# One 8 MB transfer in place of two of 4 MB for the first half of the value matrix's first turn

## The chip, the cores and the metric

The kernel runs on one core of one Trainium2 chip. The metric is the device time of one execution in microseconds (us), over several runs; lower is better. One more execution was taken by the hardware profiler, and all rows below come from that one.

## The reference, cut to what matters

The input is one image of 16 channels of 64 x 64 pixels in float32. Four stages follow one another: a blur-based restyling (`_L0_conv_ref`), a two-level window attention (`_L1_conv_ref`), two 3 x 3 convolutions with a residual (`_L2_conv_ref`), and the same two-level attention with other weights (`_L3_conv_ref`). The two attention stages hold nearly all the bytes. What they compute, cut to the products with large weights:

```python
pw = _attn(fl, Wqk_p, PDH)                    # Wqk_p 1024 x 2048
pv = _heads(fl @ Wv_p)                        # Wv_p  1024 x 1024
...
pf = _merge(pf) @ Wout_p                      # Wout_p 1024 x 1024
...
ww = _attn(_ln(pl, pln_g, pln_b), Wqk_w, WDH) # Wqk_w 1024 x 2048
...
wv = _heads(_ln(xw, wn_g, wn_b) @ Wv_w)       # Wv_w  16384 x 1024, the value matrix, 64 MB
...
wf = _merge(wf) @ Wout_w                      # Wout_w 1024 x 16384, 64 MB
```

All weights are float32 and each is used once, so each has to come from HBM once in an execution.

## The kernel before, in words

The weights of an attention stage (a layer L = 0, 1) are cut into slots of 1 MB (128 partitions x 2048 float32). A layer reads 152 slots in order: slots 0 to 7 are Wqk_p, 8 to 11 Wv_p, 12 to 19 Wqk_w, 20 to 23 Wout_p, 24 to 87 Wv_w (four turns of 16 slots) and 88 to 151 Wout_w (four more turns). On the chip there are two places for them: `ring`, 16 slots in two halves of 8, and `extra`, 4 slots. Slots 0 to 3 and 20 to 23 go to `extra`; slots 4 to 19 and all turns go to `ring`.

SyncE (SP) issues every load, in an order written out by hand, and all of them go through one DMA queue. TensorE (PE) adds 1 to the semaphore `slots_used` after the last matmul of each slot, and SP waits on that count before it issues the load that overwrites the slots. For a layer the order at its start is:

- `load_end(L, 0)` (L251): slots 0 to 3 into `extra`, 4 MB.
- `load_half(L, -1, 0)` and `load_half(L, -1, 1)` (L262): slots 4 to 11 and 12 to 19 into the two halves of `ring`, 8 MB each.
- after 4 used slots, `load_end(L, 1)`: slots 20 to 23 into `extra`, 4 MB.
- after 8 used slots, the first 4 slots of Wv_w into the first quarter of `ring`, 4 MB.
- after 12 used slots, the next 4 slots of Wv_w into the second quarter, 4 MB.
- after 20 used slots, the second half of the first turn, 8 MB.
- then a loop with one 8 MB load each time that a half of the ring has been used.

TensorE waits in `half_there` for a whole half: `half_landed[b]` rises by 16 with each transfer that has landed, and the first turn's first half waits for both 4 MB transfers. TensorE's own order in a layer is the projections of Wqk_p (L407) and Wv_p (L416), turns (L316), the window scores' projection (L424), small attention work, Wout_p (L473), then the value turns (L489) and the output turns (L515). Layer 0 is followed by the convolutions (L537 and on), and the output's last half comes in pieces (`ring<-last`).

Of the kernel before, what the change touches and what calls it, by code (L numbers as in the profile page):

```python
# [33 lines left out]
SLOT = 2048  # L34
QUARTER = 4
HALF = 8
# [18 lines left out]
N_HALVES = (TURN + N_VW + N_OUTW) // HALF  # L55
# [5 lines left out]
def piece_at(n):  # L61

    at = sum(4 * (c1 - c0) * (h1 - h0) for c0, c1, h0, h1 in LAST_PIECES[:n])
    c0, c1, h0, h1 = LAST_PIECES[n]
    return at, at + 4 * (c1 - c0) * (h1 - h0)
# [52 lines left out]
def build(nc, images, blurs, const, const_low, window_gains, small, l2w, ends, halves, last, out, windows_last):  # L118
    with ExitStack() as ctx:
        def sb(name, *shape):  # L120
            return ctx.enter_context(nc.sbuf_tensor(name, list(shape), F32))

        def sem(name):
            return ctx.enter_context(nc.semaphore(name))


        ring = sb("ring", P, TURN * SLOT)
# [53 lines left out]
        half_landed = [sem(f"half_landed{b}") for b in range(2)]  # L181
        slots_used = sem("slots_used")
# [49 lines left out]
        def used(L, s):  # L232

            return L * PER_LAYER + s
# [10 lines left out]
        @block.sync  # L245
        def _(sp):
            sp.dma_start(l0_in[:, :, :], images).then_inc(images_landed, 16)
            sp.dma_start(cst[:, 0:C_WIDE], blurs).then_inc(blurs_landed, 16)

            def load_end(L, n):  # L250
                sp.dma_start(extra[:, :], ends[2 * L + n]).then_inc(extra_landed, 16)  # L251

            def load_small():
                sp.dma_start(area[0][:, :], window_gains).then_inc(gains_landed, 16)
                sp.dma_start(area[1][0:2 * N_SMALL, 0:P], small).then_inc(small_landed, 16)
                sp.dma_start(cst[:, C_WIDE:C_LOW], const).then_inc(const_landed, 16)
                sp.dma_start(cst[0:LOW, C_LOW:], const_low).then_inc(const_landed, 16)
                sp.dma_start(l2[:, :], l2w).then_inc(l2_landed, 16)

            def load_half(L, t, b, lo=0, hi=HALF):  # L260

                sp.dma_start(ring[:, (b * HALF + lo) * SLOT:(b * HALF + hi) * SLOT],  # L262
                             halves[t * 2 + (L * N_HALVES + 2 + b)][:, lo * SLOT:hi * SLOT]).then_inc(half_landed[b], 16)

            for L in range(2):
                load_end(L, 0)
                if L == 0:
                    load_small()
                if L:
                    sp.wait_ge(slots_used, used(L, -HALF))  # L270
                load_half(L, -1, 0)
                if L:
                    sp.wait_ge(slots_used, used(L, 0))
                else:
                    sp.wait_ge(image_turned, 1)
                load_half(L, -1, 1)
                sp.wait_ge(slots_used, used(L, QUARTER))
                load_end(L, 1)

                sp.wait_ge(slots_used, used(L, 2 * QUARTER))  # L280
                load_half(L, 0, 0, 0, QUARTER)
                sp.wait_ge(slots_used, used(L, 3 * QUARTER))
                load_half(L, 0, 0, QUARTER, HALF)
                sp.wait_ge(slots_used, used(L, 5 * QUARTER))
                load_half(L, 0, 1)
                with sp.Fori(1, 2 * TURNS - L) as t:
                    for b in range(2):
                        sp.wait_ge(slots_used, t * TURN + (used(L, S_VW) + b * HALF - HALF))
                        load_half(L, t, b)

            t = 2 * TURNS - 1
            sp.wait_ge(slots_used, used(1, S_VW) + t * TURN - HALF)
            load_half(1, t, 0)
            for n, landed in enumerate(last_landed):
                lo, hi = piece_at(n)
                sp.wait_ge(slots_used, used(1, S_VW) + t * TURN - HALF + (hi + SLOT - 1) // SLOT)
                sp.dma_start(ring[:, HALF * SLOT + lo:HALF * SLOT + hi], last[:, lo:hi]).then_inc(landed, 16)

            sp.wait_ge(rows_copied, 2)
            for wy in range(2):  # L300
                sp.dma_start(out[wy], out_rows[wy * WIN:wy * WIN + LAST, :]).then_inc(rows_stored, 16)
            sp.wait_ge(wide_copied, 1)
            sp.dma_start(windows_last[:, 0:WIDE], area[5][:, 0:WIDE]).then_inc(rows_stored, 16)
            sp.wait_ge(last_copied, 1)
            sp.dma_start(windows_last[:, WIDE:BANK], area[5][:, WIDE:BANK]).then_inc(last_stored, 16)
            sp.wait_ge(last_stored, 16)
            sp.wait_ge(rows_stored, 16 * 3)
# [3 lines left out]
        def _(pe):  # L311
# [5 lines left out]

            def half_there(L, t, b):

                fills = (N_HALVES // 2 + 1, N_HALVES // 2)[b]  # L320
                before = 1 if t is None else (3, 2)[b]
                pe.wait_ge(half_landed[b], (0 if t is None else t) * 16 + 16 * (L * fills + before))

            def first_there(L, s):
                if s in (0, S_VW - QUARTER):
                    pe.wait_ge(extra_landed, 16 * (2 * L + (2 if s else 1)))
                elif s in (QUARTER, QUARTER + HALF):
                    half_there(L, None, s // HALF)
# [46 lines left out]
            for L in range(2):  # L375
# [81 lines left out]
                for h in range(HEADS):  # L457
                    b, h2, hh, a = h % 2, h // 2, h // 4, h % 4 // 2
# [22 lines left out]
                with pe.Fori(0, TURNS) as i:  # L481
                    for k in range(TURN):
                        if k % HALF == 0:
                            pe.wait_ge(staged, i * 2 + (2 * TURNS * L + k // 8 + 1))
                            half_there(L, i, k // HALF)
                        w = slot_of(S_VW + k).rearrange("p (j n) -> p j n", j=4)
                        for j in range(4):
                            at = k % 8 * 8 + j // 2 * 4
                            m = mm(bank[0][32 * j:32 * j + 4, :], stage[:, k // 8, at:at + 4], w[:, j], start=False, stop=False)  # L489
                        m.then_inc(slots_used, 1)  # L490
# [18 lines left out]
                def group(i, g):  # L509
                    for h in range(GROUP):  # L510
                        if h == 0:
                            half_there(L, i + TURNS, g)
                        w = slot_of(S_OUTW + g * GROUP + h).rearrange("p (j n) -> p j n", j=4)
                        for j in range(4):
                            m = mm(bank[6 + g][32 * j:32 * j + 32, :], wf_t[:, h, :], w[:, j],  # L515
                                   start=(h == 0), stop=(h == GROUP - 1))
                        m.then_inc(slots_used, 1)
                    return m
# [491 lines left out]
```

## Time and profile before

| what | value |
|---|---|
| time, median of 3 runs | 749.94 us (749.78 to 750.79) |
| time of the profiled execution | 749.65 us |
| its span, first to last instruction | 747.8 us |
| mean granted TensorE clock | 0.772 of 2.4 GHz |
| bytes moved by DMA | 320.57 MB, mean 429 GB/s |
| TensorE matmul, VectorE, ScalarE busy | 434.6, 91.2, 38.2 us |
| loads `ring<-halves` of 8 MB / of 4 MB | 33 / 4 |

The span is what the trace shows; the profiled execution's time is 1.85 us longer and holds the start and the end outside it. The span is cut into engines' busy time, and a chain of waits is followed back from the last instruction. For a DMA the trace shows when SP issued it, and how long after that its last part landed. A transfer is spread over 16 DMA engines; each of them writes a 4-byte completion record when its share is through, and 16 such records make a transfer complete.

### The profile page before, as it was taken

The numbers are of one execution on the slowest core, as the hardware profiler recorded it, in microseconds if no ns is written. First come the engines' busy times: TensorE is split into PE (matmuls) and PEld (weight loads), VectorE is DVE, ScalarE is ACT, GpSimd is POOL, SyncE is SP. The second block draws the span as 40 slices with busy tenths as digits, with TensorE's granted clock in tenths as the row PEclk, the third lists the DMA queues.
The fourth block names the chain that finished last, engine by engine and source line by source line (L and its number), as shares of the span: only waits on it lengthen the run. The fifth ranks groups of instructions, "written<-read, shape, count | busy, mean of one in ns | idle before, by whom it ended". The sixth has DMA issues, their size and how long they took to land.

```text
span 747.8 us, 6863 instructions
## 1 busy us (share of the span) xinstructions
PE 434.6 (58%) x3011; PEld 128.6 (17%) x3011; DVE 91.2 (12%) x254; ACT 38.2 (5%) x80; POOL 9.3 (1%) x21
## 2 busy tenths in 40 slices
PE   5698944445445455455586988544544464454457
PEld 5333200000001111111122332000000021111113
DVE  4756100000002000000005171000000020000000
ACT  2111100000000000000001010000000000000000
POOL 2100000000000000000001000000000000000000
PEclk9589877767777776776788999777777787777779
DMA  9999999999999999999999999999999999999997
GB/s 392 446 397 444 441 449 410 435 445 424 435 431 446 414 436 438 449 417 428 429 447 435 410 436 441 428 442 438 431 424 445 431 429 435 438 428 428 445 408 324
DMA packets 7928, 320.57 MB, mean 429 GB/s; under 512 B 1049, under 2 KB 1585, under 8 KB 2153
## 3 DMA queue, kind: packets, MB, share of 16 engines
q1 hardware_dynamic: 7913, 320.35, 99.3%
q8 instruction: 12, 0.20, 0.1%
q14 instruction: 3, 0.02, 0.0%
HBM read 319.86 MB, written 0.49 MB: 428 GB/s over the span
## 4 chain that ended last, share of the span: by engine, by line
DMA 64%; PE 31%; DVE 3%; ACT 1%; issue 1%; SPq 0%; DVEq 0%; ACTq 0%
DMA ring<-halves 60%; PE bank L489 10%; PE bank L515 9%; PE bank L407 4%; DMA ring<-last 4%; PE bank L424 2%; PE bank L416 2%; PE bank L539 1%; PE bank L387 0%; PE bank L334 0%; PE bank L316 0%; DMA cst<-blurs 0%; DVE ring L722 0%; PE bank L378 0%; PE bank L537 0%
## 5 line engine op out<-in xcount | busy, mean ns | idle before, releaser
L489 PE MATMUL bank<-ring,stage 128*4 128x512 f32 x1024 | 141.9, 717 | 143.5 <-DMA ring<-halves 143.5
L515 PE MATMUL bank<-ring,wf_t 128*32 128x512 f32 x960 | 137.7, 738 | 125.7 <-DMA ring<-halves 125.7
L489 PEld LDWEIGHTS bank<-ring,stage 128*4 128x4 f32 x1024 | 27.2, 97 | 258.0 <-DMA ring<-halves 157.3
L515 PEld LDWEIGHTS bank<-ring,wf_t 128*32 128x32 f32 x960 | 33.4, 133 | 219.7 <-DMA ring<-halves 129.0
L935 DVE TENSOR_TENSOR image<-bank,image 128x32 f32 (+1 forms) x30 | 5.1, 193 | 275.9 <-PE bank L316 275.9
L900 DVE COPY wv_t<-bank 128x32 f32<-128x32 f32 x2 | 0.4, 192 | 290.1 <-PE bank L316 290.1
L316 PE MATMUL bank<-ident,area 128*128 128x128 f32 (+1 forms) x117 | 18.3, 284 | 14.5 <-ACT area L656 11.1
L656 ACT COPY area<-bank 128x512 f32<-128x512 f32 x15 | 8.8, 585 | 279.6 <-PE bank L515 279.6
L407 PE MATMUL bank<-extra,area 128*64 128x512 f32 x64 | 19.3, 771 | 1.9 <-DVE area L809 1.9
L473 PE MATMUL bank<-extra,area 128*64 128x512 f32 x64 | 18.5, 743 | 1.8 <-DVE area L874 1.8
L316 PEld LDWEIGHTS bank<-ident,area 128*128 128x128 f32 (+1 forms) x117 | 12.5, 141 | 34.0 <-ACT area L656 23.8
L644 ACT COPY stage<-area 128x64 f32 x16 | 3.9, 242 | 221.3 <-PE bank L489 207.2
L424 PE MATMUL bank<-ring,pooled_n 128*32 128x512 f32 x128 | 14.6, 595 | 0.0
L850 DVE SCALAR_TENSOR_TENSOR conv_p<-v_pad,vec,conv_p 128x636 f32<-128x636 f32 x16 | 14.1, 880 | 0.4
L407 PE MATMUL bank<-ring,area 128*64 128x512 f32 x64 | 14.1, 592 | 0.0
L416 PE MATMUL bank<-ring,area 128*64 128x512 f32 x64 | 14.1, 592 | 0.0
L559 PE MATMUL bank<-ring,wf_t 128*32 128x384 f32 (+1 forms) x128 | 8.0, 382 | 1.6 <-DMA ring<-last 1.6
L407 PEld LDWEIGHTS bank<-extra,area 128*64 128x64 f32 x64 | 5.5, 176 | 14.9 <-issue 12.0
L473 PEld LDWEIGHTS bank<-extra,area 128*64 128x64 f32 x64 | 5.4, 168 | 13.4 <-issue 11.3
L690 POOL TENSOR_TENSOR area<-area,vec 128x512 f32<-128x512 f32 x2 | 2.1, 1042 | 393.9 <-DVE area L784 393.9
L334 PE MATMUL bank<-cst,ring 128*128 128x128 f32 x16 | 3.6, 418 | 4.7 <-DMA cst<-blurs 4.7
L387 PE MATMUL bank<-area,ones 128*128 128x512 f32 x4 | 3.7, 1034 | 4.3 <-ACT area L610 4.3
(202 smaller groups left out, 206.5 us busy)
## 6 DMA issues: line engine op xcount, KB each, us to landing
extra<-ends SPq DMA_DIRECT2D x4, 4096.0 KB, 17.0
ring<-halves SPq DMA_DIRECT2D x4, 4096.0 KB, 21.3
ring<-last SPq DMA_DIRECT2D x1, 3072.0 KB, 21.3
ring<-last SPq DMA_DIRECT2D x2, 1536.0 KB, 24.6
ring<-last SPq DMA_DIRECT2D x1, 1024.0 KB, 27.6
ring<-last SPq DMA_DIRECT2D x1, 768.0 KB, 28.7
ring<-halves SPq DMA_DIRECT2D x33, 29.5
ring<-images SPq DMA_DIRECT2D x1, 512.0 KB, 3.5
```

The costliest lines, as they stand in the source:

```text
L316: return mm(dst, src, ident[0:rows, 0:rows], start=True, stop=True, is_transpose=True)
L407: m = mm(bank[4 + m2][b * 64:b * 64 + 64, :], fl[:, s - S_QKP, :], w[:, m2, b], start=(s == S_QKP), stop=(s == S_VP - 1))
L416: m = mm(bank[6][b * 64:b * 64 + 64, :], fl[:, kt, :], w[:, t, b], start=(kt == 0), stop=(kt == KT - 1))
L424: m = mm(bank[7][32 * j:32 * j + 32, :], pooled_n[:, s - S_QKW, :], w[:, j * BANK:(j + 1) * BANK], start=(s == S_QKW), stop=(s == S_OUTP - 1))
L473: m = mm(bank[4][f * 64:f * 64 + 64, :], a3(8, TOK)[:, h, :], w[:, t, f], start=(h == 0), stop=(h == HEADS - 1))
L489: m = mm(bank[0][32 * j:32 * j + 4, :], stage[:, k // 8, at:at + 4], w[:, j], start=False, stop=False)
L515: m = mm(bank[6 + g][32 * j:32 * j + 32, :], wf_t[:, h, :], w[:, j], start=(h == 0), stop=(h == GROUP - 1))
L539: mm(dst[0:32, :], taps_edge[:, n, dy, 0, :], rows(dy, -1), start=False, stop=False)
L559: m = mm(dst, wf_t[:, h, :], w[:, h - h0, j], start=(h == 0 and c0 == 0), stop=(h == HEADS - 1))
L656: sc.copy(area[4 + g][:, :], bank[6 + g][:, :]).then_inc(group_copied, 1)
L850: then(v.scalar_tensor_tensor(conv_p[:, 0:159, 0:4], src, wt, conv_p[:, 0:159, 0:4], ALU.mult, ALU.add))
L935: m = v.tensor_tensor(dst, grp[:, 2 * wy:2 * wy + 2], dst, ALU.add)
```

## The change

`load_half` loses its parameters for a part of a half. At the start of each layer the load issued after 8 used slots goes away, and the load issued after 12 used slots covers all 8 slots of the half in one transfer of 8 MB. `half_there` counts one fill less for the first half. Nothing else differs, and TensorE's order is the same.

```diff
-            def load_half(L, t, b, lo=0, hi=HALF):
-
-                sp.dma_start(ring[:, (b * HALF + lo) * SLOT:(b * HALF + hi) * SLOT],
-                             halves[t * 2 + (L * N_HALVES + 2 + b)][:, lo * SLOT:hi * SLOT]).then_inc(half_landed[b], 16)
+            def load_half(L, t, b):
+
+                sp.dma_start(ring[:, b * HALF * SLOT:(b + 1) * HALF * SLOT], halves[t * 2 + (L * N_HALVES + 2 + b)]).then_inc(half_landed[b], 16)
...
                 sp.wait_ge(slots_used, used(L, QUARTER))
                 load_end(L, 1)
 
-                sp.wait_ge(slots_used, used(L, 2 * QUARTER))
-                load_half(L, 0, 0, 0, QUARTER)
                 sp.wait_ge(slots_used, used(L, 3 * QUARTER))
-                load_half(L, 0, 0, QUARTER, HALF)
+                load_half(L, 0, 0)
                 sp.wait_ge(slots_used, used(L, 5 * QUARTER))
                 load_half(L, 0, 1)
...
             def half_there(L, t, b):
 
-                fills = (N_HALVES // 2 + 1, N_HALVES // 2)[b]
-                before = 1 if t is None else (3, 2)[b]
-                pe.wait_ge(half_landed[b], (0 if t is None else t) * 16 + 16 * (L * fills + before))
+                before = 1 if t is None else 2
+                pe.wait_ge(half_landed[b], (0 if t is None else t) * 16 + 16 * (L * (N_HALVES // 2) + before))
```

## Rows read from the trace of the kernel before

**Rows 1.** The page: the DMA queue that carries the loads, and the chain's shares.

```profile
q1 hardware_dynamic: 7913, 320.35, 99.3%
...
DMA 64%; PE 31%; DVE 3%; ACT 1%; issue 1%; SPq 0%; DVEq 0%; ACTq 0%
```

**Rows 2.** The chain in order of time: start, length, what; projection of Wqk_p, both layers.

```profile
36.21 16.90 PE bank L407 x64
...
409.80 16.13 PE bank L407 x64
```

**Rows 3.** Timeline of SyncE's issues: start, length, line, what.

```profile
0.81 0.39 SPq L247 DMA_DIRECT2D ring<-images  x1
...
60.02 0.33 SPq L262 DMA_DIRECT2D ring<-halves  x1
...
419.11 0.33 SPq L251 DMA_DIRECT2D extra<-ends  x1
...
432.84 0.33 SPq L262 DMA_DIRECT2D ring<-halves  x1
...
745.89 0.36 SPq L305 DMA_DIRECT2D windows_last<-area  x1
```

**Rows 4.** DMA issues at 419.11, 425.97, 432.84 and 442.35; us to landing last.

```profile
extra<-ends SPq DMA_DIRECT2D x1, 4096.0 KB, 14.8
...
ring<-halves SPq DMA_DIRECT2D x1, 4096.0 KB, 17.7
...
ring<-halves SPq DMA_DIRECT2D x1, 4096.0 KB, 20.5
...
ring<-halves SPq DMA_DIRECT2D x1, 31.2
```

**Rows 5.** The same of layer 0: issued at 46.28, 53.15, 60.02, 69.53.

```profile
extra<-ends SPq DMA_DIRECT2D x1, 4096.0 KB, 19.2
...
ring<-halves SPq DMA_DIRECT2D x1, 4096.0 KB, 22.1
...
ring<-halves SPq DMA_DIRECT2D x1, 4096.0 KB, 25.0
...
ring<-halves SPq DMA_DIRECT2D x1, 34.8
```

**Rows 6.** DMA packets of 431.1:431.6, 432.7:433.5 and 432.7:432.84; under 512 B: completion records.

```profile
DMA packets 18, 0.33 MB, mean 655 GB/s; under 512 B 8, under 2 KB 8, under 8 KB 8
...
DMA packets 18, 0.33 MB, mean 410 GB/s; under 512 B 8, under 2 KB 8, under 8 KB 8
...
DMA packets 8, 0.16 MB, mean 1170 GB/s; under 512 B 3, under 2 KB 3, under 8 KB 3
```

**Rows 7.** DMA packets of layer 0's stretch 61.1:63.3.

```profile
DMA packets 27, 0.88 MB, mean 402 GB/s; under 512 B 0, under 2 KB 0, under 8 KB 0
```

**Rows 8.** DMA of 0:3: busy tenths in 40 slices of 0.075 us, first load's landing.

```profile
DMA  0000000000000000000000008906196354163929
...
ring<-images SPq DMA_DIRECT2D x1, 512.0 KB, 3.5
```

**Rows 9.** Windows behind the last store's issue: stretch, engines' busy time, PEclk, DMA share, GB/s.

```profile
745.90:746.70 0.80, 0.00 (x0) 0.00 (x0) 0.00 (x0) 0.00 (x0) 0.00 (x0) 1.00 0.00 0
```

**Rows 10.** The page's DMA issues: the last store.

```profile
windows_last<-area SPq DMA_DIRECT2D x1, 64.0 KB, 1.6
```

**Rows 11.** DMA of 464.2:466 (queue, packets, MB, share), and packets of 472.5:473.2.

```profile
q8 instruction: 1, 0.02, 3.5%
...
DMA packets 6, 0.33 MB, mean 468 GB/s; under 512 B 1, under 2 KB 1, under 8 KB 1
```

**Rows 12.** Windows at the start of L407 in layers 0 and 1, columns as in rows 9.

```profile
36.20:42.00 5.80, 5.79 (x14) 1.71 (x16) 5.25 (x20) 1.98 (x4) 0.00 (x0) 0.50 1.20 520
...
409.80:414.00 4.20, 4.20 (x10) 1.23 (x12) 2.95 (x10) 1.70 (x3) 0.00 (x0) 0.50 0.84 361
```

**Rows 13.** Timeline of TensorE: layer 1's first value matmuls.

```profile
457.36 1.04 PE L489 MATMUL bank<-ring,stage 128*4 128x512 f32 x8
```

## The prediction

> **What bounds the kernel now.** I read the page first: the one queue that carries all loads is busy for 99.3% of the span, and 64% of the chain of waits is DMA [rows 1]. So the end is set by how many bytes go through the queue and by how long it stands empty; a microsecond in which it is empty is a microsecond on the end, because nothing later can win it back. The reader should therefore not ask what TensorE waits for, but whether the queue still holds work when SP issues the next load. For that I put two views side by side at the start of each layer: SP's issues [rows 3] and the time from issue to landing [rows 4, 5].
>
> In layer 1 the load of `extra` is issued at 419.11 and lands 14.8 us later, at 433.9. The first 4 MB of Wv_w is issued at 425.97 and lands 17.7 us later, at 443.7. The second 4 MB is issued at 432.84 and lands 20.5 us later, at 453.3 [rows 3, 4]. Landings are 9.7 us apart, so the queue works through 4 MB in that time and never waits. But look at the second issue: 432.84 is only 1.1 us before the load of `extra` has landed. What keeps the queue filled there is the first 4 MB, issued 6.9 us earlier, and that is the load that goes away.
>
> In layer 0 the same sums leave room: the load of `extra` lands at 46.28 + 19.2 = 65.5, and the second 4 MB is issued at 60.02, 5.5 us ahead of that [rows 3, 5].
>
> "Landed" is the last of 16 engines, so I looked at when each was through. The completion records of layer 1's `extra` load come in two groups: 8 between 431.1 and 431.6, and 8 between 432.7 and 433.5, 3 of these before 432.84 [rows 6]. The early eight idle first if nothing follows. They have 1.5 us to spare against the late eight, which is why their idle time alone costs nothing; the late group ends each transfer and so the kernel.
>
> **The change part by part.** *The issue at 8 used slots goes away*, one per layer. SP gains about 0.3 us of issue time [rows 3] in each layer; SP is waiting for TensorE there, so that is worth nothing. TensorE waited for both 4 MB in one wait, so landing the first of them early had no user.
>
> *The 8 MB load is issued at 12 used slots*, at the time at which the second 4 MB was: the order of TensorE is the same and its data up to there are the same. In layer 0 that is 60.02. A load issued to an idle queue starts its first packet about 1.04 us after its issue: the very first load is issued at 0.81 and its first packet is in the 25th slice of 0.075 us, from 1.8 on [rows 3, 8]. So layer 0's would start at about 61.1, and up to 63.3 no engine has completed the load of `extra` [rows 7]: the transfer ahead hides all of it, with 2.2 us left over. Without that cover it would cost what layer 1 pays.
>
> In layer 1 the cover is gone. The new load is issued at 432.84 and can start at 433.9 or later; the late engines are through at 432.7 to 433.5, the early ones at 431.1 to 431.6 [rows 3, 6]. All 16 now stand idle and start again together.
>
> How long it takes from issue to full speed is not shown for a half MB per engine out of an idle queue, so I bound it. From below: behind the last store's issue at 745.89 no packet moves for 0.80 us [rows 3, 9], so at least about 0.85. From above: the first load (0.52 MB) lands 3.5 us after its issue [rows 8]. At the loads' rate (8.39 MB in two landings' distance of 19.4 us, 0.43 MB per us) its bytes take 1.2 us, and the report of a landing about 0.4 (the last store's 1.6 us [rows 10] less 0.85 before its packets and some 0.35 for them). 3.5 - 1.2 - 0.4 leaves 1.9. That load was the program's first and has rows of 4 KB, the one in question has rows of 64 KB in the middle of a stream; it is nearer to the 1.04 of the first packet than to the whole 1.9, so I take 1.3.
>
> Which late engine sets the end? The next landing but one is 442.35 + 31.2 = 473.6, 20.2 us after 453.3 where 8 MB else takes 19.4 [rows 4]. Its last record stands alone in 472.5 to 473.2, behind a fetch of instructions in the stretch from 464.2 [rows 11]: an engine of the late group was held up by some 0.8 us and ended last from then on. Three of the eight candidates were through before 432.84, four soon after; the rows don't name the one. I take 432.8, with 433.1 as the other end.
>
> *One transfer instead of two*: in layer 0 the two 4 MB and the `extra` load's end lie 65.5 to 85.0, 19.5 us, and the 8 MB behind them 85.0 to 104.3, 19.3 [rows 5]; in layer 1 both are 19.4 [rows 4]. So merging saves 0 to 0.2 us a layer. I take 0.1.
>
> Sum: 432.84 + 1.3 - 432.8 = 1.34 lost in layer 1, 0.2 saved in both layers: +1.1 us. On the profiled execution's 749.65 that is 750.8. The median shown is 0.29 above the profiled execution, so 751.1 is what I predict for a median. With the bounds: 432.84 + 0.85 - 433.1 - 0.4 = +0.2 at the least, 432.84 + 1.9 - 432.8 - 0 = +1.9 at the most.
>
> On the TensorE side the first half now lands at about 454.5 to 455. Its first value matmul starts at 457.36 [rows 13], behind the small attention work, so nobody waits for it. The load behind it is issued at 442.35 [rows 4], far ahead of need.
>
> The Trainium skill, page "DMA: Bandwidth & Descriptors", section "Latency and other measured facts", gives about 0.6 us to the first byte of a load issued from SP. By it the queue would restart at 433.4 and the sum would be +0.4; the trace shows 0.8 and 1.04 us to the first packet, so I stay with the rows.
>
> **The rivals.**
>
> *The hole is longer.* The time of 12 used slots hangs on TensorE's clock. At the start of the projections it runs at 1.2 GHz (granted 0.50), for 4.2 us or more in layer 1 and for 5.8 in layer 0, after stretches in which TensorE had little to do [rows 12]; the 64 matmuls of Wqk_p take 16.13 us in layer 1 and 16.90 in layer 0 [rows 2]. If layer 1's rise comes as late as layer 0's did, the issue moves by 0.77: +1.1 + 0.77 = +1.9, and 751.9. With a start of 1.9 us too, it is 0.6 more: +2.5, 752.4. Before the change this lateness had 6.9 us of cover. This decides once the loss exceeds 1.5 us, a start of 1.7 us alone or of 1.3 with TensorE 0.4 late. Against it: one layer's row is what it is, and nothing makes it later in the mean.
>
> *The load is hidden anyway.* The same clock, the other way: if TensorE comes to 12 slots 1.3 us sooner (a slow stretch 2.6 us shorter, since half the speed loses half the time), the new load starts before the late engines are through and only the saving is left: 749.94 - 0.2 = 749.7. For it: 1.34 us is a small hole. Against it: the slow stretch would have to shrink to 1.6 us.
>
> *Merging saves a fixed cost, and the kernel is faster.* If each transfer paid its own start and report one behind the other, as the lone store does (1.6 us for 0.35 us of packets [rows 10]), a transfer less per layer would give back 1.25 us twice: 749.94 - 2.5 = 747.4. It decides if landings of two 4 MB loads are more than 1 us further apart than those of 8 MB. The rows have 0 to 0.2 us [rows 4, 5], so the costs are hidden by the loads behind; hardly a chance.
>
> [...]
>
> **How the numbers follow.** A difference under 0.2%, 1.5 us, is about what a measurement of this kernel can't tell from none. The forecast, a hole in layer 1 that costs +0.3 to +1.5 us: 0.50. A longer hole, +1.5 to +2.5 or more: 0.31. Hidden, -0.3 to +0.3: 0.15. Faster by a saved fixed cost: 0.04. So faster 0.04, within 0.2% 0.65, slower 0.31. The predicted time is the forecast's 751.1. The range runs from 749.7, the hidden case, to 752.4, the longest hole of the rival, which leaves out the fixed cost's rival and what lies beyond 2.5 us; the forecast's own is 750.2 to 751.5.
>
> **What would show it.** In the profile after, the loads' packets stop in layer 1 around 431 to 434: completion records of `extra`, then no new packet until about 1 us behind SP's issue at 432.8, and all engines start together. The 8 MB load lands some 20.5 to 22 us after its issue. Layer 0 shows no such stop, and its 8 MB load lands at 85.0 as before. The landings behind the stop are all late by the same 1 to 1.5 us, to the end. The prediction is wrong if that stop is there and the end doesn't move, if TensorE waits for the first half in layer 1, if a stop appears in layer 0, or if the stop is well over 3 us for the late engines.

## The result and the profile after

The median is 751.07 us over 22 runs (750.01 to 752.87); the kernel before, in the same runs, has 749.79 (749.48 to 750.79). The ratio is 1.0018, with a 95% interval of 1.0012 to 1.0023: 1.28 us slower in the medians, 0.9 to 1.7 us by the interval. The interval leaves out a ratio of 1, but it is not clear of the 0.2% that I took as the bound of what can be told apart. The spread tells as much as the median: single runs now lie 2.9 us apart, before 1.3, and 17 of the 22 are above 750.5 us, before 2 of 22.

The profiled execution has the longest time of the 22, 752.87 us. Its queue, against [rows 1]:

```profile
span 751.1 us, 6854 instructions
...
q1 hardware_dynamic: 7625, 320.35, 99.0%
```

SyncE's issues after, to set beside [rows 3]: the merged load of layer 0, layer 1's `extra` load, the merged load of layer 1.

```profile
59.87 0.33 SPq L262 DMA_DIRECT2D ring<-halves  x1
...
420.86 0.33 SPq L251 DMA_DIRECT2D extra<-ends  x1
...
434.59 0.33 SPq L262 DMA_DIRECT2D ring<-halves  x1
```

The same three in the view of DMA issues, us to landing last, to set beside [rows 4, 5]:

```profile
ring<-halves SPq DMA_DIRECT2D x1, 26.4
...
extra<-ends SPq DMA_DIRECT2D x1, 4096.0 KB, 14.0
...
ring<-halves SPq DMA_DIRECT2D x1, 23.1
```

The windows of layer 1 around that issue (stretch, engines, granted clock, DMA share by packets' starts, GB/s):

```profile
431.00:432.00 1.00, 1.00 (x8) 0.37 (x6) 0.00 (x0) 0.00 (x0) 0.00 (x0) 1.00 0.91 393
432.00:433.00 1.00, 1.00 (x6) 0.28 (x4) 0.00 (x0) 0.00 (x0) 0.00 (x0) 1.00 0.31 131
433.00:434.00 1.00, 1.00 (x8) 0.28 (x4) 0.00 (x0) 0.00 (x0) 0.00 (x0) 1.00 0.08 33
434.00:435.00 1.00, 1.00 (x9) 0.52 (x6) 0.00 (x0) 0.40 (x1) 0.00 (x0) 1.00 0.00 0
435.00:436.00 1.00, 1.00 (x14) 0.83 (x16) 0.39 (x1) 0.76 (x2) 0.00 (x0) 1.00 2.83 926
```

Read the last two columns downward. The last packets of `extra` start in the first three windows, the window 434 to 435 has no load's packet, and at 435 to 436 some 0.93 MB start together, the first pieces (64 KB each) of 14 of the 16 engines: the stop that was forecast. The DMA packets of 434.59 to 435.5 confirm that no packet starts for 0.9 us behind the issue, and those of 435.5 to 435.6 are the first:

```profile
DMA packets 0, 0.00 MB, mean 0 GB/s; under 512 B 0, under 2 KB 0, under 8 KB 0
...
DMA packets 4, 0.26 MB, mean 2621 GB/s; under 512 B 0, under 2 KB 0, under 8 KB 0
```

This execution is 3.2 us over the profiled one of before, and not all of that is the stop. The first 8 MB load of all, of layer 0, is issued at 4.85 and lands 33.0 us later, at 37.85; before, the same load (issued at 4.51) took 32.0 and landed at 36.51. Both rows are from the view of DMA issues, before and after:

```profile
ring<-halves SPq DMA_DIRECT2D x1, 32.0
```

```profile
ring<-halves SPq DMA_DIRECT2D x1, 33.0
```

That is 1.3 us lost ahead of anything that the change touches; by layer 1 some 0.95 is left of it (`extra` lands at 434.86, before at 433.91). The stop has to be judged by the medians and by the experiments.

### The profile page after: what moved, and what is told of

It is laid out like the page before. It is cut to its first block, busy times and chain, and to the rows that moved or that the text cites. A ratio compares the mean times of both kernels' runs of the same rounds, so it can differ in the third digit from the quotient of the medians.

```text
span 751.1 us, 6854 instructions
## 1 busy us (share of the span) xinstructions
PE 432.2 (58%) x3011; PEld 129.2 (17%) x3011; DVE 91.3 (12%) x254; ACT 38.3 (5%) x80; POOL 9.3 (1%) x21
## 4 chain that ended last, share of the span: by engine, by line
DMA 64%; PE 31%; DVE 3%; issue 1%; ACT 0%; SPq 0%; DVEq 0%; ACTq 0%
DMA ring<-halves 60%; PE bank L485 10%; PE bank L511 9%; PE bank L403 4%; DMA ring<-last 4%; PE bank L420 2%; PE bank L412 2%; PE bank L535 1%; PE bank L330 1%; PE bank L313 0%; DMA cst<-blurs 0%; DVE ring L718 0%; PE bank L374 0%; PE bank L335 0%; PE bank L533 0%
## 5 line engine op out<-in xcount | busy, mean ns | idle before, releaser
L403 PE MATMUL bank<-extra,area 128*64 128x512 f32 x64 | 18.5, 743 | 1.7 <-DVE area L805 1.7
L469 PE MATMUL bank<-extra,area 128*64 128x512 f32 x64 | 15.9, 654 | 1.9 <-DVE area L870 1.9
L403 PEld LDWEIGHTS bank<-ring,area 128*64 128x64 f32 x64 | 4.5, 137 | 9.2 <-issue 9.2
```

What stands on the lines that cost most here:

```text
L403: m = mm(bank[4 + m2][b * 64:b * 64 + 64, :], fl[:, s - S_QKP, :], w[:, m2, b], start=(s == S_QKP), stop=(s == S_VP - 1))
L469: m = mm(bank[4][f * 64:f * 64 + 64, :], a3(8, TOK)[:, h, :], w[:, t, f], start=(h == 0), stop=(h == HEADS - 1))
```

## The experiments

Most kernels below are written with one table in place of the hand-written issues of the first turn's first half; each entry is (used slots to wait for, first slot, end slot), and `half_there` counts the fills accordingly:

```diff
+                for at, lo, hi in FIRST[L]:
+                    sp.wait_ge(slots_used, used(L, at))
+                    load_half(L, 0, 0, lo, hi)
```

The kernel before is `((8,0,4),(12,4,8))` for both layers, the kernel after `((12,0,8),)`.

**Which layer.** The merged load in layer 0 alone, and in layer 1 alone:

```diff
+FIRST = (((12, 0, 8),), ((8, 0, 4), (12, 4, 8)))   # l0_merged
+FIRST = (((8, 0, 4), (12, 4, 8)), ((12, 0, 8),))   # l1_merged
```

> Only layer 0 gets the one 8 MB load at 12 used slots; layer 1 keeps its two of 4 MB. Theory (the queue stands empty in layer 1 because the load comes late): the load ahead hides it in layer 0, so -0.1 us against the kernel before, within 0.5 us, and a spread of the runs as narrow as before. Rival A (one transfer of 8 MB is itself dearer than two of 4 MB, wherever it stands): half of the change's +1.3 us, +0.65. Rival B (a hole in both layers): +0.5 us or more.

> Only layer 1 gets the one 8 MB load; layer 0 keeps two of 4 MB. Theory: the whole change, +1.3 us (0.8 to 1.8), and single runs spread over some 2 to 3 us as in the kernel after, since TensorE's clock sets the hole. Rival A (8 MB itself dearer) and rival B (a hole in both layers): about +0.65 us.

Measured: layer 0 alone 749.80 us against 749.92, ratio 1.0001 (0.9992 to 1.0010), single runs from 749.44 to 751.37, the kernel before in the same rounds from 749.57 to 751.37. Layer 1 alone 751.69, ratio 1.0019 (1.0010 to 1.0028), single runs from 749.90 to 752.57. The change's loss is in layer 1. Layer 0's interval by itself still reaches +0.75 us; what rivals A and B fall by is layer 1, where they have +0.65 and the interval begins at +0.75.

**Merging, or issuing late.** Two transfers of 4 MB as before, both at 12 used slots:

```diff
+FIRST = (((12, 0, 4), (12, 4, 8)),) * 2   # two_late
```

> Two transfers of 4 MB in both layers as before, but both issued at 12 used slots. Theory: only the time of issue counts, so as slow as the kernel after, +1.3 us (0.8 to 1.9), with the same wide spread and the same stop in layer 1. Rival A (the size of the transfer): as before, within 0.3 us.

Measured: 751.00 us against 749.92, ratio 1.0012 (1.0003 to 1.0021), runs from 749.99 to 752.67. So it is slower without any merging: the time of issue is what costs.

**A small cover.** 1 MB at 8 used slots, 7 MB at 12:

```diff
+FIRST = (((8, 0, 1), (12, 1, 8)),) * 2   # one_seven
```

> 1 MB issued at 8 used slots and the other 7 MB in one transfer at 12. Theory: 1 MB keeps the queue filled for some 2.4 us, which is more than the hole of 1.3 to 2 us, so the time is that of the kernel before, within 0.4 us, and the spread is narrow again. Rival A (a large transfer is dearer): +0.8 to +1.3 us, nearly the kernel after.

Measured: 749.84 us against 749.92, ratio 1.0001 (0.9992 to 1.0010), runs from 749.69 to 750.74. The profiled executions of this kernel and of the one above make the cleanest pair, because TensorE reaches 12 slots at nearly the same time in both. SyncE's issue in layer 1, 7 MB here:

```profile
433.81 0.33 SPq L263 DMA_DIRECT2D ring<-halves  x1
```

and two of 4 MB in the kernel with both late:

```profile
433.66 0.81 SPq L263 DMA_DIRECT2D ring<-halves  x2
```

The windows of this kernel around it, columns as above:

```profile
432.00:433.00 1.00, 1.00 (x8) 0.31 (x6) 0.00 (x0) 0.00 (x0) 0.00 (x0) 1.00 0.64 270
433.00:434.00 1.00, 1.00 (x7) 0.30 (x4) 0.00 (x0) 0.18 (x1) 0.00 (x0) 1.00 0.99 418
434.00:435.00 1.00, 1.00 (x12) 0.99 (x10) 0.17 (x1) 0.98 (x2) 0.00 (x0) 1.00 1.70 590
```

and of the kernel with both late:

```profile
432.00:433.00 1.00, 1.00 (x6) 0.28 (x4) 0.00 (x0) 0.00 (x0) 0.00 (x0) 1.00 0.23 98
433.00:434.00 1.00, 1.00 (x8) 0.46 (x5) 0.00 (x0) 0.33 (x1) 0.00 (x0) 1.00 0.00 0
434.00:435.00 1.00, 1.00 (x10) 0.84 (x8) 0.32 (x1) 0.82 (x2) 0.00 (x0) 1.00 1.55 434
```

With 1 MB ahead of it, no window is empty, and that execution takes 749.82 us; without it, 433 to 434 is empty, and that execution takes 752.47. The wide spread of the runs (about 1 us here, 2.7 with both late) comes and goes with the cover.

**What later idle time costs.** The merged load at 16 used slots, in one layer at a time:

```diff
+FIRST = (((16, 0, 8),), ((8, 0, 4), (12, 4, 8)))   # l0_later
+FIRST = (((8, 0, 4), (12, 4, 8)), ((16, 0, 8),))   # l1_later
```

> In layer 0 one 8 MB load, issued only at 16 used slots (about 65.9 in the trace of before, 5.9 us later than 12 slots); layer 1 keeps two of 4 MB. Theory: the cover of 2.2 us is used up, the late engines stand idle from 65.0 to some 67.4, so +2.4 us against the kernel before (2.1 to 3.0). Rival (layer 0 has slack of its own that takes up idle time of the queue): 0 to +0.5 us.

> In layer 1 one 8 MB load, issued only at 16 used slots (about 438.8 in the trace of before, 5.9 us later than 12 slots); layer 0 keeps two of 4 MB. Theory: each microsecond of an empty queue goes on the end, so 5.9 + 1.3 to 1.9, +7.2 to +7.8 us against the kernel before; TensorE then waits some 3 us for the first half, which costs nothing more. Rival (later stages take up a part of it): +3 to +6 us.

Measured: layer 0 753.02 us against 749.81, ratio 1.0049 (1.0034 to 1.0065), +3.2; layer 1 757.26, ratio 1.0104 (1.0089 to 1.0120), +7.45. In the trace of the latter the load is issued at 439.01, 6.2 us later than before's 432.84 [rows 3], and 7.45 is the change's 1.28 and 6.2 more (by the interval the 7.45 is 6.7 to 9.0): nothing later is seen to take up a part of it. Its issue, the next load's issue, and the first one's landing:

```profile
439.01 0.33 SPq L263 DMA_DIRECT2D ring<-halves  x1
...
442.44 0.33 SPq L263 DMA_DIRECT2D ring<-halves  x1
```

```profile
ring<-halves SPq DMA_DIRECT2D x1, 21.9
```

Here all engines start from idle and no other load is ahead. 21.9, less the 19.4 that 8 MB takes and the 0.4 of a landing's report, is 2.1 us from the issue to full speed, for the engine that lands last. TensorE waits for this half, on its timeline:

```profile
460.97 5.31 PE L489 MATMUL bank<-ring,stage 128*4 128x512 f32 x32 [3.45 <-DMA ring<-halves]
```

and the 7.45 leaves no room for a cost of that wait: the next load stands in the queue from 442.44. Layer 0's +3.2 is a little over the expected 2.1 to 3.0. Its load went out at 66.31, 0.4 us later than I expected, and its start takes 2.1 and not 1.3 us; its cover of 2.2 us is used up, as the issue and the windows show:

```profile
66.31 0.33 SPq L263 DMA_DIRECT2D ring<-halves  x1
...
64.00:65.00 1.00, 1.00 (x19) 0.71 (x16) 0.96 (x2) 0.00 (x0) 0.00 (x0) 1.00 0.15 66
65.00:66.00 1.00, 1.00 (x13) 0.40 (x14) 0.68 (x3) 0.00 (x0) 0.00 (x0) 1.00 0.00 0
66.00:67.00 1.00, 1.00 (x16) 0.33 (x12) 0.97 (x3) 0.26 (x1) 0.00 (x0) 1.00 0.00 0
67.00:68.00 1.00, 1.00 (x16) 0.32 (x12) 0.93 (x3) 0.16 (x1) 0.00 (x0) 1.00 2.99 1049
```

**What merging saves.** The kernel before with every 8 MB load issued as two of 4 MB, none of them late:

```diff
+                for n in range(lo, hi, QUARTER):
+                    sp.dma_start(ring[:, (b * HALF + n) * SLOT:(b * HALF + n + QUARTER) * SLOT],
+                                 halves[t * 2 + (L * N_HALVES + 2 + b)][:, n * SLOT:(n + QUARTER) * SLOT]).then_inc(half_landed[b], 16)
```

> The kernel before with all 33 loads of 8 MB of the value and output matrices and the projections issued as two of 4 MB at the same time: 33 transfers more, none of them late. It measures what merging two transfers saves by itself. Theory (0.07 to 0.12 us each, hidden behind the loads ahead): +2.3 to +4.0 us. Rival (a transfer pays its start and report, 1.25 us, one behind the other): +40 us. No cost of a transfer at all: 0.

Measured: 752.62 us against 749.81, ratio 1.0039 (1.0026 to 1.0053), +2.8 for 33 transfers more, 0.085 us each. Halving a load also halves its pieces, from 64 KB of a partition to 32 KB, so the 0.085 holds both; this run doesn't part them.

**TensorE's clock.** Seven matmuls in layer 1 whose results nobody uses, while TensorE waits for VectorE, in the kernel after:

```diff
+            def busy(L, n):
+                for _ in range(n if L else 0):
+                    mm(bank[7][:, :], ones, pixels, start=True, stop=True)
...
                 m.then_inc(pool_ready, 1)
+                busy(L, 4)
...
+                busy(L, 3)
                 fl = a3(0, TOK)
                 pe.wait_ge(fl_ready, L + 1)
```

> The kernel after with seven more matmuls in layer 1 whose results nobody uses, in stretches before the projections in which TensorE waits for VectorE, to keep its clock granted at 2.4 GHz. Theory (TensorE's clock sets when 12 slots are used, and so the hole): the projections start at full clock, 12 slots are used up to 2 us sooner, the hole closes to 0.5 us or less, +0 to +0.5 us against the kernel before, and single runs lie within 1 us. Rival (the clock plays no part): as the kernel after, +1.3 us.

Measured: 749.79 us against 749.81, ratio 1.0001 (0.9992 to 1.0010), ten of eleven runs from 749.45 to 750.08, one at 751.19. The first window below is the one in which VectorE prepares the projections' input, the second lies inside the projection of Wqk_p; the granted clock is the third column from the right. The chain shows Wqk_p's 64 matmuls, and SyncE's timeline the issue behind them:

```profile
407.00:410.00 3.00, 3.00 (x9) 1.27 (x8) 2.54 (x7) 0.49 (x2) 0.04 (x1) 1.00 1.16 502
...
414.00:416.00 2.00, 2.00 (x12) 0.69 (x10) 0.00 (x0) 0.00 (x0) 0.00 (x0) 1.00 0.98 426
```

```profile
410.75 13.88 PE bank L413 x64
```

```profile
431.54 0.33 SPq L263 DMA_DIRECT2D ring<-halves  x1
```

In the kernel after, the same windows and the same matmuls of Wqk_p:

```profile
407.00:410.00 3.00, 2.34 (x4) 1.17 (x4) 2.59 (x5) 0.91 (x3) 0.94 (x1) 0.50 1.26 546
...
414.00:416.00 2.00, 2.00 (x8) 0.52 (x6) 0.60 (x1) 0.00 (x0) 0.00 (x0) 0.50 0.94 397
```

```profile
411.19 16.49 PE bank L403 x64
```

With 2.4 GHz granted in these windows instead of 1.2, the projection takes 13.88 us instead of 16.49, and the load goes out at 431.54 instead of 434.59 (2.6 us of it by the projection, the rest by an earlier start of it). That is so early that its start of 2.1 us is over about when the late engines are through with `extra` (433.5 in [rows 6]). The seven matmuls might help by themselves, so the kernel before got them too:

> The kernel before (two transfers of 4 MB in both layers) with the same seven matmuls in layer 1 whose results nobody uses. Theory: with the queue filled, TensorE's clock ahead of the projections is worth nothing, so 0 us against the kernel before, within 0.3; what the seven matmuls gave back in the merged kernel was the hole and nothing else. Rival (a higher clock helps by itself): -0.5 to -1.3 us.

Measured: 749.79 us against 749.80, ratio 0.9998 (0.9989 to 1.0007), although its projection takes 13.88 us as well. By the interval they are worth -0.8 to +0.5 us there, so what they give back in the merged kernel is the hole, as far as these runs can tell.

## Why the prediction held, point by point

*The queue is the bound, and an empty queue goes on the end.* Shown: 6.2 us of later issue cost 6.2 us more, within the interval above.

*The early 4 MB, issued at 8 used slots, was the cover.* Shown from both sides: late without merging is slow, 1 MB of early cover is enough.

*Layer 0 hides it, with 2.2 us left.* Shown: nothing is lost there at 12 slots, and at 16 the cover is gone and the end moves by 3.2.

*From issue to full speed, 1.3 us.* This term was too small: the load from an idle queue needs 2.1 to its slowest engine, outside my bound of 1.9. The prediction reckoned with the first packet, 1.0 us behind the issue, and with little more. But the first pieces of all engines, started together, are slow as well: at 435 to 436 in the trace of after, 926 GB/s come with a DMA share of 2.83, which is 327 GB/s for full use of the 16 engines, and at 431 to 432 it is 393 with 0.91, or 432. A piece of 64 KB takes some 3.2 us there instead of 2.4, 0.8 us more.

*Which late engine sets the end, 432.8.* This term was too early by about as much. With 2.1 in the sum and 432.8 kept, the forecast would have been +1.9, and the medians gave +1.28. The profiled executions agree with the last of the 16 engines instead. In the trace of before its completion record is the only one of 433.4 to 433.5, and the load of `extra` lands some 0.4 us behind it, at 433.9:

```profile
DMA packets 2, 0.03 MB, mean 328 GB/s; under 512 B 1, under 2 KB 1, under 8 KB 1
```

Out of an idle queue 8 MB takes 2.5 us more from issue to landing than it takes in a filled one (21.9 less 19.4, report included). So an execution should lose its issue + 2.5 - 433.9 (in layer 0: - 65.5); the 0.1 for a transfer less is left out:

| profiled execution | issue | by this sum | its time less the median of before in its rounds |
|---|---|---|---|
| the kernel after | 434.59 | +3.2 | +3.1 |
| both of 4 MB late | 433.66 | +2.3 | +2.6 |
| layer 1 alone merged | 431.68 | +0.3 | +0.1 |
| clock held up | 431.54 | +0.1 | +0.1 |
| layer 1 at 16 slots | 439.01 | +7.6 | +7.6 |
| layer 0 at 16 slots | 66.31 | +3.3 | +2.8 |

With 433.5 in place of 432.8 and 2.1 in place of 1.3 the prediction's sum is 432.84 + 2.1 - 433.5 - 0.2 = +1.2. Its two errors, 0.8 and 0.7, nearly cancel, so the agreement of 751.1 with 751.07 is luck to that extent, though the mechanism is the one that was forecast. The sums of the table lie within 0.5 us of what was measured; with 432.8 kept, the five of layer 1 would be 0.4 to 0.9 us too high. The table is read from single executions, and its 2.5 from one of them; no run changes the end of the last engine alone.

The Trainium skill (page "DMA: Bandwidth & Descriptors", section "Latency and other measured facts") gives about 0.6 us to the first byte of such a load. This trace agrees if that is counted from the end of SyncE's issue row: 434.59 + 0.33 = 434.92, and the first packet starts between 435.5 and 435.6. Counted from the issue's start, as the prediction did, it is over 0.9 us.

*One transfer less saves 0.1 us.* Measured 0.085. The rows of layer 1 were misread for it: the 8 MB behind the two 4 MB takes 442.35 + 31.2 - 453.3 = 20.2 us in [rows 4], not 19.4, so only layer 0's 19.5 and 19.3 bear on the saving. The rival that a merged transfer gives back a fixed cost of 1.25 us falls with the measurement: hidden behind other loads, a transfer costs 0.085.

*The rival of the longer hole* names TensorE's clock, and the traces bear that out as the source of the spread, but the projections are the smaller part of it. Single executions are set apart by the time of the issue: 750.02 us with 431.68 (layer 1 alone merged), 752.47 with 433.66 (both late). The issue of the first, its clock while layer 0's last 64 output matmuls (L515) run, and from the chain these matmuls and those of Wqk_p:

```profile
431.68 0.33 SPq L263 DMA_DIRECT2D ring<-halves  x1
...
375.60:384.00 8.40, 8.40 (x64) 2.02 (x64) 0.00 (x0) 0.00 (x0) 0.00 (x0) 0.83 1.07 460
...
375.50 8.60 PE bank L515 x64
...
409.05 15.73 PE bank L407 x64
```

and the same of the kernel with both late, whose issue stands above:

```profile
375.60:384.00 8.40, 8.24 (x54) 2.11 (x57) 0.00 (x0) 0.00 (x0) 0.00 (x0) 0.67 1.10 472
...
375.76 9.75 PE bank L515 x64
...
410.44 16.31 PE bank L407 x64
```

Of the 1.98 us between the two issues, 0.58 lies in Wqk_p, the lateness that [rows 2] show between the layers; 1.15 lies in the output matmuls ahead, at a mean granted clock of 0.83 against 0.67, and 0.26 in their start. The seven matmuls leave that part as it is, and so they show that an earlier issue closes the hole, not by themselves what spreads the runs. I gave this rival as a case beside the forecast; it is rather one mechanism with it: single runs reach from +0.2 to +3.1 us, and the median lies between. With the clock held up, the rival of the hidden load comes true: +0.0.

*Nobody waits for the first half in layer 1.* By the prediction's own sign this failed, by a little: in the profiled execution of after, the 8 MB land 23.1 us behind the issue, at 457.7, and not 20.5 to 22 us behind it, and TensorE's timeline has a wait of 0.25 us. The sum of the table has no room for a cost of it, as for the wait of 3.45 above.

```profile
457.74 4.48 PE L485 MATMUL bank<-ring,stage 128*4 128x512 f32 x40 [0.25 <-DMA ring<-halves]
```

No version beats the kernel before: merging in layer 0 alone, a cover of 1 MB, and the clock held up all come out at its time.

## What to carry to other kernels

Where a DMA queue is the bound, ask of every load what else stands in the queue when it is issued, and how long that lasts, engine by engine; splitting a load pays when its first piece can go out before the queue runs dry, and a piece of 1 MB was enough here. Merging transfers that are hidden behind others is worth next to nothing (0.085 us each), while the hole from one late issue is paid in full. A time that hangs on TensorE's clock showed itself here in the spread of the runs (2.9 us against 1.3) more than in the median (1.28 us). And a forecast that meets the median need not have its terms right: the profiled executions, each with its own time of issue, tell more of the terms than the median does.

## What the runs showed of the hardware that was not expected

A load of 8 MB issued to an idle queue needed 2.1 us from its issue until its slowest engine ran as if at full speed: its first packet starts after about 1 us, and the first pieces of all engines, started together, run at about three quarters of the usual rate (327 against 432 GB/s).

That the 16 DMA engines don't run in step was known from [rows 6], where they complete one transfer in two groups 1.5 us apart. The kernel with the clock held up bears out that the early group's idle time is free, within its interval of -0.6 to +0.7 us. Eight completion records of its `extra` load fall in 431.2 to 431.9, the first of the two rows below; from 431.9 to 432.4, the second, only one piece of 32 KB starts, of `extra` itself, since those of the merged load have 64 KB; and its time is that of the kernel before. By the table, a hole costs what the last engine loses.

```profile
DMA packets 15, 0.23 MB, mean 328 GB/s; under 512 B 8, under 2 KB 8, under 8 KB 8
...
DMA packets 1, 0.03 MB, mean 66 GB/s; under 512 B 0, under 2 KB 0, under 8 KB 0
```
